# Reordering TensorE's and ScalarE's steps, and moving the last ten stores to SyncE, in a pooled neighbour MLP kernel

## What was changed

TensorE's steps stand in a new order, with 5 fillers per step in place of 11. ScalarE issues the store of half 1 at the head of a step and that of half 0 after the moments. SyncE issues the stores of the last five images after its last load. The weights get semaphores of their own, and image 1 is loaded ahead of w2, w3 and the enlargement weights.

```diff
+            sp.dma_start(w1_sb[:], w1.rearrange("(t p) h -> p t h", p=P)).then_inc(w1_in, 16)
+            for t in range(CT):
+                load((None, 1), t)
             n = 0
             for dst, src in (
-                (w1_sb[:], w1.rearrange("(t p) h -> p t h", p=P)),
                 (w2_sb[:], w2.rearrange("(t p) h -> p t h", p=P)),
                 (w3_sb[:], w3.rearrange("(t p) h -> p t h", p=P)),
                 (up_sb[:], up_w),
             ):
...
-            for k in range(1, RING):
+            for k in range(2, RING):
                 for t in range(CT):
                     load((None, k), t)
...
             def step(c):   # SyncE
                 if exists(c, 3) and exists(c, 3 - RING):
+                    reload(shifted(c, 3), 0)
                     reload(shifted(c, 3), 1)
-                if exists(c, 4) and exists(c, 4 - RING):
-                    reload(shifted(c, 4), 0)
-
-            steps(sp, step, 4)
+
+            steps(sp, step, 3)
+
+            for k in range(B - RING, B):
+                for t in range(CT):
+                    last = NCH * (t + 1) - 1
+                    if joins_to(last) > joins_to(last - NCH):
+                        sp.wait_ge(joined, k * JOINS + joins_to(last))
+                    sp.wait_ge(added, k * ADDS + adds_to(last))
+                    sp.dma_start(out_v[k * CT + t], img[:, k % RING, t, :]).then_inc(store_done[k % RING][t], 16)
...
             # TensorE's first_layer, and second_layer when q == 0
-                        pe.wait_ge(weights_in, 16 * WEIGHT_DMAS)
+                        pe.wait_ge(w1_in, 16)
...
+                    if not later(c):
+                        pe.wait_ge(weights_in, 16 * (WEIGHT_DMAS - 3))
...
             # TensorE's step, after first_layer
                     upsample(shifted(c, -1), 0)
                     upsample(shifted(c, -1), 1)
-                if exists(c):
-                    keep_clock(c, 4, 3)
-                if exists(c, -1):
                     upsample(shifted(c, -1), 2)
                 if exists(c):
-                    keep_clock(c, 3, 3)
+                    keep_clock(c, 2, 3)
+                if exists(c, 1):
+                    shift(shifted(c, 1), 1)
                 if exists(c, -1):
                     upsample(shifted(c, -1), 3)
-                if exists(c, 1):
-                    shift(shifted(c, 1), 1)
-                if exists(c, -1):
                     upsample(shifted(c, -1), 4)
                 if exists(c):
                     second_layer(c, 0)
                     second_layer(c, 1)
-                if exists(c, -1):
-                    upsample(shifted(c, -1), 5)
-                if exists(c):
                     second_layer(c, 2)
                     second_layer(c, 3)
-                    keep_clock(c, 2, 4)
+                if exists(c, -1):
+                    upsample(shifted(c, -1), 5)
                 if exists(c, 1):
                     group_moments(shifted(c, 1))
-                if exists(c, -1):
-                    upsample(shifted(c, -1), 6)
-                if exists(c):
-                    keep_clock(c, 2, 4)
+                if exists(c):
+                    keep_clock(c, 3, 4)
                 if exists(c, 2):
                     shift(shifted(c, 2), 0)
                 if exists(c, -1):
+                    upsample(shifted(c, -1), 6)
                     upsample(shifted(c, -1), 7)
                 if exists(c):
                     last_layer(c, 0)
...
             def store(c, t):   # ScalarE
+                if c[0] is None and c[1] >= B - RING:
+                    return
...
             def step(c):   # ScalarE
+                if exists(c, -2):
+                    store(shifted(c, -2), 1)
                 if exists(c, -1):
                     middle_part(shifted(c, -1), 0)
                     middle_part(shifted(c, -1), 1)
...
                     lift(shifted(c, -1), 0)
-                if exists(c, -2):
-                    store(shifted(c, -2), 1)
                 if exists(c, 1):
                     squares(shifted(c, 1), 0, 1)
                 if exists(c):
                     relu1(c, 0)
+                if exists(c, 1):
+                    read_shift(shifted(c, 1), 1)
+                if exists(c):
                     relu1(c, 1)
                 if exists(c, 1):
-                    read_shift(shifted(c, 1), 1)
                     squares(shifted(c, 1), 1, 0)
-                if exists(c, -1):
-                    store(shifted(c, -1), 0)
...
                     read_moments(shifted(c, 1))
+                if exists(c, -1):
+                    store(shifted(c, -1), 0)
```

More of the change, by code:

```diff
@@ L112, in conv_preact_program @@
         weights_in = sem("weights_in")
+        w1_in = sem("w1_in")
+        consts_in = sem("consts_in")
         consts_set = sem("consts_set")
@@ L211, in _ @@
                 n += 1
-            assert n == WEIGHT_DMAS - 2
-            for k in range(1, RING):
+            assert n == WEIGHT_DMAS - 3
+            for k in range(2, RING):
                 for t in range(CT):
@@ L253, in add @@
                 if n == 0 and not later(c):
-                    dve.wait_ge(weights_in, 16 * WEIGHT_DMAS)
+                    dve.wait_ge(consts_in, 16 * 2)
                 dve.wait_ge(up_made, num(c) * CH + n + 1)
@@ L385, in step @@
                     upsample(shifted(c, -1), 1)
-                if exists(c):
-                    keep_clock(c, 4, 3)
-                if exists(c, -1):
                     upsample(shifted(c, -1), 2)
                 if exists(c):
-                    keep_clock(c, 3, 3)
-                if exists(c, -1):
-                    upsample(shifted(c, -1), 3)
+                    keep_clock(c, 2, 3)
                 if exists(c, 1):
@@ L396, in step @@
                 if exists(c, -1):
+                    upsample(shifted(c, -1), 3)
                     upsample(shifted(c, -1), 4)
@@ L400, in step @@
                     second_layer(c, 1)
+                    second_layer(c, 2)
+                    second_layer(c, 3)
                 if exists(c, -1):
                     upsample(shifted(c, -1), 5)
-                if exists(c):
-                    second_layer(c, 2)
-                    second_layer(c, 3)
-                    keep_clock(c, 2, 4)
                 if exists(c, 1):
                     group_moments(shifted(c, 1))
-                if exists(c, -1):
-                    upsample(shifted(c, -1), 6)
                 if exists(c):
-                    keep_clock(c, 2, 4)
+                    keep_clock(c, 3, 4)
                 if exists(c, 2):
@@ L425, in _ @@
         def _(act):
-            act.dma_start(bias_sb[:], biases).then_inc(weights_in, 16)
-            act.dma_start(part_sb[:], part_w).then_inc(weights_in, 16)
+            act.dma_start(bias_sb[:], biases).then_inc(consts_in, 16)
+            act.dma_start(part_sb[:], part_w).then_inc(consts_in, 16)
             def read_shift(c, t):
@@ L467, in relu1 @@
                 if not later(c) and m == 0:
-                    act.wait_ge(weights_in, 16 * WEIGHT_DMAS)
+                    act.wait_ge(consts_in, 16 * 2)
                 act.wait_ge(pairs_made, num(c) * HT + m + 1)
```

## What the kernel has to compute

```python
fs = gn(x).reshape(B, C, 8, 8, 8, 8).mean(axis=(3, 5))      # group norm, 8x8 cells
nb = stack of the 9 shifted copies of pad(fs)               # (B, 64, 9, C)
pairs = concat([centre broadcast to 9, nb], axis=-1)        # (B, 64, 9, 2C)
h = relu(einsum('bnkf,fh->bnkh', pairs, w1) + b1)
h = relu(einsum('bnkh,hg->bnkg', h, w2) + b2)
rel = einsum('bnkg,gc->bnkc', h, w3) + b3
agg = rel.mean(axis=2)                                      # (B, C, 8, 8)
return x + resize(agg, (B, C, 64, 64), 'bilinear')
```

## Where the time went without the edit

| Reading | Value |
|---|---|
| Median of three runs | 1294.89 us |
| Profiled execution | 1296.96 us, span 1295.1 us |
| TensorE busy, granted clock (mean) | 1055.0 us (81%), 0.945 |
| VectorE busy | 1122.9 us (87%) |
| ScalarE busy | 984.8 us (76%) |
| GpSimd busy | 928.2 us (72%) |
| DMA | 539.28 MB, mean 416 GB/s |
| TensorE waiting for a load (L291) | 111.2 us in 78 waits |
| VectorE waiting for `up_ps` (L258) | 144.3 us in 176 waits |

### One profiled run, no edit

The page is one execution under the profiler, slowest core; times in us unless marked ns, Lnnn a source line. Parts: engine busy times, 40 slices in busy tenths (PEclk is TensorE's granted clock), DMA queues, the critical chain, the costliest instruction groups (busy, mean ns, idle before and its releaser), DMA issues.

```text
span 1295.1 us, 19256 instructions
## 1 busy us (share of the span) xinstructions
PE 1055.0 (81%) x4917; PEld 663.4 (51%) x4917; DVE 1122.9 (87%) x642; ACT 984.8 (76%) x1729; POOL 928.2 (72%) x1604
## 2 busy tenths in 40 slices
PE   2798888879878888878887887788878878888885
PEld 2555555545555554555554554455545545554552
DVE  4699999988888888888988898889888988899885
ACT  4798888877877778778777787787777877777772
POOL 0688877776777767777777677677776777777774
PEclk9999999998999898899899899988998999899897
DMA  9999999999999999999999999999999999999977
GB/s 351 425 364 422 431 430 430 431 432 429 429 429 430 431 431 430 430 429 431 429 426 420 414 425 423 422 413 412 426 429 421 422 428 421 416 418 425 425 309 321
DMA packets 38640, 539.28 MB, mean 416 GB/s; under 512 B 4454, under 2 KB 5734, under 8 KB 5734
## 3 DMA queue, kind: packets, MB, share of 16 engines
q1 hardware_dynamic: 19911, 270.61, 50.3%
q10 hardware_dynamic: 18711, 268.45, 48.6%
HBM read 270.60 MB, written 268.44 MB: 416 GB/s over the span
## 4 chain that ended last, share of the span: by engine, by line
DMA 63%; POOL 14%; issue 8%; ACT 7%; PE 5%; ACTq 1%; DVE 1%; SPq 1%; POOLq 0%; DVEq 0%
DMA out_dram<-img 39%; DMA img<-x_dram 24%; ACT junk L442 5%; POOL h L604 3%; POOL h L616 3%; POOL img L651 2%; POOL rest L635 2%; POOL stack L644 2%; PE l_ps L343 1%; PE up_ps L363 1%; POOL nb_sum L626 1%; PE small_ps L317 1%; ACT h L471 1%; DVE img L258 1%; ACT high L491 1%
## 5 line engine op out<-in xcount | busy, mean ns | idle before, releaser
L258 DVE SCALAR_TENSOR_TENSOR img<-img,bias_sb,up_ps 128x1024 f32<-128x1024 f32 x448 | 554.9, 1276 | 144.6 <-PE up_ps L363 144.3
L240 DVE TENSOR_REDUCE block_sum<-img 128x64 f32<-128x4096 f32 x128 | 564.8, 4412 | 17.5 <-DMA img<-x_dram 17.5
L442 ACT ACTIVATE junk<-img,shift 128x2048 bf16<-128x2048 f32 x256 | 511.5, 1998 | 14.5 <-ACT shift L432 4.1
L363 PE MATMUL up_ps<-up_sb,stack 120*128 120x512 bf16 x1024 | 312.5, 399 | 63.0 <-POOL stack L644 51.6
L616 POOL TENSOR_TENSOR h<-h 128x256 f32<-128x256 f32 (+2 forms) x384 | 193.3, 503 | 180.7 <-ACT h L480 160.6
L334 PE MATMUL l_ps<-h,w_sb 128*128 128x288 f32 x1024 | 282.4, 419 | 27.7 <-ACT h L471 27.4
L334 PEld LDWEIGHTS l_ps<-h,w_sb 128*128 128x128 f32 x1024 | 186.1, 191 | 121.9 <-issue 43.5
L604 POOL TENSOR_TENSOR h<-neigh,centre 128x192 f32<-128x192 f32 x384 | 207.0, 575 | 9.2 <-ACT neigh L463 8.8
L374 PE MATMUL shift_ps<-up_sb 120*128 120x510 bf16 x693 | 200.6, 395 | 0.0
L363 PEld LDWEIGHTS up_ps<-up_sb,stack 120*128 120x128 bf16 x1024 | 86.2, 107 | 157.3 <-issue 88.7
L343 PE MATMUL l_ps<-w_sb,nb_sum 128*120 128x256 f32 x512 | 151.0, 448 | 11.8 <-POOL nb_sum L626 11.7
(11 more groups left out here) (29 smaller groups left out, 805.9 us busy)
## 6 DMA issues: line engine op xcount, KB each, us to landing
img<-x_dram SPq DMA_DIRECT2D x128, 2048.0 KB, 17.2
out_dram<-img ACTq DMA_DIRECT2D x128, 2048.0 KB, 25.5
up_sb<-up_w_dram SPq DMA_DIRECT2D x1, 960.0 KB, 17.8
w_sb<-w_dram SPq DMA_DIRECT2D x1, 512.0 KB, 13.4
w_sb<-w_dram SPq DMA_DIRECT2D x2, 256.0 KB, 13.7
group_sb<-group_w_dram SPq DMA_DIRECT2D x1, 128.0 KB, 2.5
bias_sb<-biases_dram ACTq DMA_DIRECT2D x1, 3.0 KB, 2.3
part_sb<-part_w_dram ACTq DMA_DIRECT2D x1, 0.9 KB, 8.4
```

Source lines behind the costliest of these rows:

```text
L240: nc.vector.tensor_reduce(block_sum[:, slot(c), t, :].rearrange("p (a b) -> p a b", a=GRID), img[:, slot(c), t, :].rearrange("p (a r b s) ...
L258: nc.vector.scalar_tensor_tensor(out=pix, in0=pix, scalar=b3_sb[:, t:t + 1], in1=up_ps[:, q % 2, :], op0=ALU.add, op1=ALU.add).then_inc(ad ...
L363: mm = nc.tensor.matmul(up_ps[:, q % 2, b * 512:(b + 1) * 512], stack[:, half * C + t * P:half * C + (t + 1) * P], up_sb[:, pix:pix + 512] ...
L442: nc.scalar.activation(junk[:], img[:, slot(c), t, part * SQ:(part + 1) * SQ], ACT.Square, bias=shift64[:, slot(c), t:t + 1], scale=-64.0, ...
```

## Expected

The prediction took the middle as bound by the DMA engines and the drain by computing. It took 4 us (stores) and 1.5 us (ReLU), together 5.5, from 1294.9, about 1289.4; it predicted 1289 us, range 1280 to 1297.

## Measured

The edit hardly moved the run time (-0.36%).

The changed kernel takes 1291.11 us (median; 1290.22 to 1293.51) beside 1295.72 us of the kernel before on the same chip: a ratio of 0.9964, 95% interval 0.9953 to 0.9975. It is faster by 4.6 us, 0.36%.

The account below looks back on a forecast made before the run.

Parts of the forecast that it names:

- the earlier load of image 1: Start of the kernel: image 1 starting earlier was to land in slack, with no gain counted.
- The middle: 600 to 1100 us: full DMA engines set the pace; same bytes, so it should stay near 19.9 us per image.
- The stores moved to SyncE: Tail: last ten halves stored behind SyncE's last load, deferred bytes filling the drain's hole; say 4 us gained.
- the last load: Tail: with the last ten halves stored behind it, the last loads were to land perhaps 10 us sooner.
- the long step: Tail: TensorE's first-layer step from 1200.76 to 1222.86, 22.1 us against about 17.6 without load waits; most of 4.5 us returned.
- The ReLU that waits behind a store: Tail: ScalarE waits with the store for GpSimd's join before its next ReLU; moving the store was counted at 1.5 us.
- The danger of the later store of half 0: Every step: store some 5 us later; DMA queues empty 0.3 us in 60 steps, costing 18 us, about 1307; slower 0.14.

## Looking back

### Why the prediction was right in the time and wrong in the place

**The time.** 1289 us was forecast, in a range of 1280 to 1297 us; the kernel takes 1291.11 us, a gain of 4.6 us (ratio 0.9964, 0.9953 to 0.9975) where 5.5 were summed. That the sum came close is luck: a term of about 2.9 us was missing, and the two that were counted, 5.5 us for the moved stores and the ReLU behind them, were worth about 1.6.

**The main cause is the start.** The prediction said that the earlier load of image 1 lands in slack, because the DMA engines set the pace. That step failed: they set the pace only while they have something to move. In the kernel before, the ring's first ten loads are done by about 65 us, only one store is under way, and no slot can be loaded until it lands; from 65 to 70 us the core moves 113 GB/s (DMA share 0.44), after the change 428 GB/s. The difference is 1.6 MB, worth 3.7 us at 422 GB/s. Most of it is kept: by the DMA packets of the two traces the kernel after is ahead by 1.1 MB at 150 us and again by 1.1 MB at 1100 us, with the DMA engines full in both between 600 and 1100 us. (In a second profile of the whole change the lead is smaller, 0.2 and 0.6 MB.) The first layer of image 0 starts at 24.46 us in place of 27.66, because image 1's load stands behind 0.5 MB of weights and not 2.0 MB, so that its `shift` no longer holds TensorE. Half 1's first store goes out at 63.36 in place of 69.44 us; the first loads and the new order both bring it forward (to 65.10 and 65.31 us, each alone).

The runs bear out the size. The three parts of the change (first loads, moved stores, new order) were run in all eight combinations, so four pairs of kernels differ in the first loads alone: their ratios differ by 0.16, 0.20, 0.30 and 0.25%, on average 0.23% or 2.9 us of the 4.6, give or take some 1.2 us (an estimate from the intervals of the single ratios). In the strongest single pair, all of the change but the new first loads gave 0.9992 (0.9982 to 1.0002) against 0.9967 (0.9956 to 0.9979) for the whole change beside it; the medians there differ by less, 1.5 us. That the missing bytes are the way in which the first loads act is read from the traces. Over the first 150 us the five profiles with the new first loads moved 402 GB/s on average, the four without 394: 1.3 MB, some 3 us at the rate of the middle. It rests on one or two profiles of each kernel, whose starts differ between executions: the two groups overlap (397 to 406 and 385 to 400).

**The middle: right.** The forecast kept 19.9 us per image. From 600 to 1100 us both kernels move 422 GB/s at a DMA share of 1.01; 15.5 us less of TensorE work in that stretch (413.56 to 398.02) bought nothing there.

**The stores moved to SyncE: right about the last load, wrong about the long step, and mis-sized.** It was forecast that the last loads land 10 us sooner and that a step of 22.1 us shrinks toward 17.6, worth 4 us. The last load did land 12 us sooner (1235.8 in place of 1247.9 us), taking 8.9 us in place of 17.4. But the long step shrank only to 20.6 us. The load that the forecast named for it, issued at 1220.60, landed at 1237.95, after that step had ended at 1222.86. In the kernel after, the load that the long step waited for was issued at 1197.20, behind a store of 1171.59, before anything was held back. The loads that did come sooner are those of steps that took 18.1 and 18.3 us in any case, within 0.7 us of the 17.6 us that the forecast put for a step without waits for loads (no row shows the 17.6 itself; the last such step of the kernel after took 17.5). From the first layer that begins the long step to the end, the profiled kernels need 94.3 us before and 92.7 after, a gain of 1.7 us; and with the moved stores taken out of the change the same stretch took 91.9 us in its profile, so single profiles cannot carry this term. The times do: four pairs of kernels that differ in the moved stores alone give 0.03, 0.07, 0.22 and 0.17%, on average 0.12% or 1.6 us, give or take some 1.2 us, for the stores and the ReLU together. The stores alone gave 0.9997 (0.9979 to 1.0014). The two larger differences are those beside the new order; whether the order makes the stores worth more is not shown.

**The ReLU that waits behind a store: too large.** 1.5 us was forecast for it. In the last image, the time from the first layer to the last addition is 28.9 us before and 29.0 after; the step ahead of it went from 18.3 to 17.5. So 0.8 us at most in these two profiles.

**The danger of the later store of half 0: it did not come.** The feared loss of 18 us was to come from DMA queues that run empty in every step; the middle stays full (share 1.01). At the start the later place does show: with the new order alone the first store left at 60.91 us in place of 57.42. But the second left at 65.31 in place of 69.44, and from 60 to 70 us more was moved than before (324 and 424 GB/s against 410 and 113). Over four pairs of kernels that differ in the order alone, the ratios move by +0.14, 0.00, -0.05 and -0.10%: nothing on average. The new order alone gave 1.0014 (0.9999 to 1.0028), and why the smaller hole of its profile brought its median nothing stays open; the profiled execution was 2.1 us quicker than that median.

### What to carry to other kernels

A kernel that is bound by transfers in its middle can still be made faster at its start: look for the moment when the first loads into a ring are done and the first stores have hardly begun, and price the missing bytes by the rate of the middle. Here the hole was narrowed by loading the second image ahead of weights that are wanted later, so that the first stores and reloads come sooner. In the tail, ask of each load that is to come sooner whether the step that waits for it was issued late enough to profit, and whether that step is not already at the pace of the busiest engine. And where a change has three parts, run all eight combinations: a single pair here left a part open by a factor of two or more, the average of four narrowed it.

### What the runs showed that was not expected

Issuing a load can hold the queue of the engine that issues it while earlier loads are under way: in the kernel before, SyncE spent 4.89 us on the one issue of the enlargement weights, where an image half takes 0.33 us later in the run, and image 1 came out behind it.

```profile
4.67 4.89 SPq L210 DMA_DIRECT2D up_sb<-up_w_dram  x1
9.61 5.38 SPq L198 DMA_DIRECT2D img<-x_dram  x8
```

In the kernel after that wait is still there (4.92 us on w2 and w3), but image 1 goes out ahead of it, at 2.71 us. It is no matter of weights: there the issue of one half of image 3, at 14.31 us, took 4.42 us.

The granted clock of the start differs between executions. From 50 to 60 us it was 0.50, the lower of the two levels (1.2 GHz), in the profile of the change without its new first loads, 0.80 on average in the second run of the whole change, and 1.00 in that change's first run and in the kernel before; with the stores alone moved, and all 11 fillers, it was 0.78. Two kernels that begin with the same instructions moved 400 and 385 GB/s over their first 150 us. A single profile of a hole at the start therefore shows its place better than its size.
